# Queries' bias as a matmul, and the second normalisation on ScalarE, in a fused attention and mixture-of-experts block

**Profile.** One profiled execution on the slowest core, in us unless ns is written; L12 is line 12 of the kernel. 1 busy time (PEld: TensorE's weight loads), 2 busy tenths in 40 slices (PEclk: granted clock), 3 DMA queues, 4 the chain that ended last, 5 costly groups with the idle time before them and its releaser, 6 DMA issues.

```text
span 410.4 us, 10136 instructions
## 1 busy us (share of the span) xinstructions
PE 350.4 (85%) x3458; PEld 311.8 (76%) x3458; DVE 268.4 (65%) x689; ACT 194.9 (47%) x363; POOL 182.5 (44%) x258
## 2 busy tenths in 40 slices
PE   2748799978978895529999999999999999999990
PEld 1537687767767695427999889999999998999980
DVE  1689688888987989589654444444455556667730
ACT  2359988869786793023333233333333333323320
POOL 7436635474884787836022333333333322253331
PEclk9969886689686886558999999999999999999996
DMA  6999993000110121246233333333322222243212
GB/s 203 330 369 341 329 322 127 15 13 15 67 67 14 41 80 65 81 120 213 55 54 54 54 54 54 54 54 54 54 44 45 46 27 33 35 69 58 28 24 26
DMA packets 31143, 38.83 MB, mean 95 GB/s; under 512 B 3435, under 2 KB 27960, under 8 KB 31096
## 3 DMA queue, kind: packets, MB, share of 16 engines
q1 hardware_dynamic: 22856, 28.38, 21.6%
q0 software_dynamic: 7248, 9.72, 13.6%
q10 hardware_dynamic: 992, 0.09, 0.2%
HBM read 25.28 MB, written 12.90 MB: 93 GB/s over the span
## 4 chain that ended last, share of the span: by engine, by line
PE 69%; DVE 11%; ACT 6%; issue 5%; DMA 4%; POOL 2%; SPq 1%; POOLq 0%; DVEq 0%; ACTq 0%
PE pS L983 25%; PE pP L1001 24%; PE pO L832 5%; PE pP L823 4%; PE pT L898 2%; ACT W L732 2%; DMA prob<-in_v_b 2%; POOL token_rows L536 2%; DVE mx L1268 1%; PE pS L933 1%; PE pT L868 1%; PE pO L954 1%; DVE prob L1276 1%; PE pT L954 1%; DMA out<-rows,blk_tok 1%
## 5 line engine op out<-in xcount | busy, mean ns | idle before, releaser
L619 POOL DMA_INDIRECT out<-rows,blk_tok x39 | 62.5, 1602 | 148.9 <-ACT rows L757 127.4
L1001 PE MATMUL pP<-W 128*128 x936 | 105.8, 273 | 0.0
L1001 PEld LDWEIGHTS pP<-W 128*128 128x128 f16 x936 | 91.3, 98 | 10.4
L983 PE MATMUL pS<-probT,W 128*128 128x256 f16 x768 | 88.0, 275 | 0.1
L1513 DVE CAST W<-prob 128x512 f16<-128x512 f32 x78 | 33.7, 432 | 80.5 <-PE pP L1001 73.8
L983 PEld LDWEIGHTS pS<-probT,W 128*128 x768 | 75.8, 99 | 9.8 <-issue 0.5
L746 ACT ACTIVATE prob<-pS 128x512 f32<-128x512 f32 x78 | 46.6, 597 | 53.4 <-PE pS L983 53.4
L757 ACT ACTIVATE rows<-pP,blk_w 128x256 f32<-128x256 f32 x39 | 16.8, 472 | 88.6 <-PE pP L1001 88.6
L1515 DVE TENSOR_TENSOR W<-prob,W 128x512 f16<-128x512 f32 x78 | 54.1, 694 | 2.7
L604 POOL TENSOR_TENSOR W<-W 128x256 f16<-128x256 f32 x72 | 51.3, 741 | 7.5 <-ACT W L732 7.5
L832 PE MATMUL pO<-vbd,probT 128*128 128x51 f32 (+1 forms) x320 | 45.4, 296 | 0.0
(11 more groups left out here) (195 smaller groups left out, 427.8 us busy)
## 6 DMA issues: line engine op xcount, KB each, us to landing
W<-in_w SPq DMA_DIRECT2D x16, 1024.0 KB, 5.9
rows<-token_rows SPq DMA_DIRECT2D x39, 132.5 KB, 2.7
X<-in_x SPq DMA_DIRECT2D x4, 512.0 KB, 9.0
out<-X SPq DMA_DIRECT2D x16, 128.0 KB, 2.3
token_rows<-wqs SPq DMA_DIRECT2D x8, 132.5 KB
out<-rows,blk_tok POOLq DMA_INDIRECT x39, 4.2
token_rows<-rows,sloti POOLq DMA_INDIRECT x32, 2.8
prob<-in_wkT SPq DMA_DIRECT2D x1, 256.0 KB, 3.2
```

The costliest lines, as they stand in the source:

```text
L619: pool.indirect_dma_start(out=out[:, :], out_offset=bass.IndirectOffsetOnAxis(ap=blk_tok[:, n:n + 1], axis=0), in_=yb[:, i % 2, h, :], in_ ...
L983: mm = pe.matmul(hbank[s % NS][:, m * w:(m + 1) * w], w1c, xT[:, xp, k, :], start=(n == 0), stop=(n == 3 * KD - 1))
L1001: mm = pe.matmul(ybank[i % 2][:, h * D:(h + 1) * D], hidS[:, s % NS, hp, m * w + h * P:m * w + (h + 1) * P], We[:, at(e), 2 + f // (KF // ...
```

**Old kernel.**

| what | value |
|---|---|
| median of 3 runs | 414.1 us (412.55 to 417.54) |
| profiled execution, its own time | 412.41 us |
| span of its trace | 410.4 us |
| TensorE, busy | 350.4 us, 85% |
| VectorE, busy | 268.4 us, 65% |
| ScalarE, busy | 194.9 us, 47% |
| GpSimd, busy | 182.5 us, 44% |
| chain that ended last, TensorE's share of the span | 69% |
| chain that ended last, VectorE's and ScalarE's share | 11% and 6% |
| 100 to 125 us: VectorE, ScalarE, TensorE busy | 22.93, 20.95, 19.80 of 25 us |
| 100 to 125 us: mean granted clock of TensorE | 0.77 |

**Reference program.**

```python
x = x + tanh(g_xattn) * attention(layernorm(x), ctx, mask, q_w, q_b, k_w, k_b, v_w, v_b)
x = x + tanh(g_ffn) * moe(layernorm(x), gate_w, w1, w2)     # 8 experts, top 2

def attention(h, c, ...):            # 16 heads of 16
    q = split_heads(h @ q_w.T + q_b)
    k = split_heads(c @ k_w.T + k_b)
    v = split_heads(c @ v_w.T + v_b)
    scores = where(mask, -inf, einsum('bhqd,bhkd->bhqk', q, k) / sqrt(16))
    return einsum('bhqk,bhkd->bhqd', softmax(scores), v)

def layernorm(x):                    # eps = 1e-5
    return (x - mean(x)) / sqrt(var(x) + eps)
```

**Patch.** The bias of the queries is laid out as a row, scaled and divided by 32, and split by VectorE in the setup into three bfloat16 parts, each on 32 partitions (`qrow`). In the projection of each tile TensorE multiplies these 96 rows with ones first and adds the products of weights and rows to that, in the same accumulation. ScalarE and VectorE then make the high and the low part of the queries for both groups of heads with one operation each, without a bias. The second normalisation is made by ScalarE as `x * rstd + shift`, between its copy of `xnT` and its copies of the weights; GpSimd makes `shift = -mean * rstd` with two more operations. Two hunks that only declare semaphores are left out.

```diff
--- before.py
+++ after.py
@@ -158,11 +158,11 @@
         pairm = sb("pairm", [P, 2, 1], F32)
         chunkm = sb("chunkm", [P, NC, CH], F32)
         maskrow = sb("maskrow", [P, B, 1, LK], BF16)
-        qb = sb("qb", [P, NG], F32)
-        qb16 = sb("qb16", [P, NG], F32)
+        qrow = sb("qrow", [3 * 32, D], BF16)
         kb = sb("kb", [P, NG], F32)
         gains = sb("gains", [P, 4], F32)
         gffn = sb("gffn", [P, 1], F32)
+        qrest = rows[0:3 * 32, 2:4, 0:D]
         iota_i = rows[:, :, :].rearrange("p a d -> p (a d)")[:, 0:2 * NU].bitcast(I32).rearrange("p (s j) -> p s j", s=2)
         stat1 = xn2T[:, :, :].rearrange("p a d -> p (a d)")[:, 0:NT * 6].rearrange("p (t s) -> p t s", t=NT)
         mv1 = sb("mv1", [P, NT, 2], F32)
@@ -179,6 +179,8 @@
         mv2 = sb("mv2", [P, 2, 2], F32)
         ve2 = sb("ve2", [P, 2, 1], F32)
         rstd2 = sb("rstd2", [P, 2, 1], F32)
+        nmean2 = sb("nmean2", [P, 2, 1], F32)
+        shift2 = sb("shift2", [P, 2, 1], F32)
 
         logit = sb("logit", [P, NT, E], F32)
         rt = {n: sb("rt_" + n, [P, GT, E], F32) for n in
@@ -548,6 +554,10 @@
                     pool.tensor_scalar(ve2[:, a, :], mv2[:, a, 1:2], EPS, None, ALU.add).then_inc(ve2_done, 1)
                     pool.wait_ge(ve2_done, t + 1)
                     pool.tensor_tensor(rstd2[:, a, :], ve2[:, a, :], neghalf[:, 0:1], ALU.pow).then_inc(rstd2_done, 1)
+                    pool.tensor_scalar(nmean2[:, a, :], mv2[:, a, 0:1], -1.0, None, ALU.mult).then_inc(nmean2_done, 1)
+                    pool.wait_ge(rstd2_done, t + 1)
+                    pool.wait_ge(nmean2_done, t + 1)
+                    pool.tensor_tensor(shift2[:, a, :], nmean2[:, a, :], rstd2[:, a, :], ALU.mult).then_inc(shift2_done, 1)
 
             def scatter_while_last_tile(s, u, grp):
 
@@ -623,16 +633,15 @@
 
         @block.scalar
         def _(act):
-            act.dma_start(qb[:, :], q_b).then_inc(small_in, 16)
             act.dma_start(kb[:, :], k_b).then_inc(small_in, 16)
             act.dma_start(gains[:, 0:1], g_xattn.rearrange("(o d) -> o d", o=1).broadcast_to([P, 1])).then_inc(gains_in, 16)
             act.dma_start(gains[:, 1:2], g_ffn.rearrange("(o d) -> o d", o=1).broadcast_to([P, 1])).then_inc(gains_in, 16)
             act.dma_start(maski[:, :, :], mask.rearrange("(o b) k -> o b k", o=1).broadcast_to([P, B, LK])).then_inc(mask_in, 16)
+            act.dma_start(qrest[:, 0, :], q_b.rearrange("(o d) -> o d", o=1).broadcast_to([3 * 32, D])).then_inc(qb_in, 16)
             act.dma_start(gate[:, :, :], gate_w.rearrange("(k p) e -> p k e", p=P)).then_inc(gate_in, 16)
             act.wait_ge(gains_in, 32)
             act.activation(gains[:, 2:4], gains[:, 0:2], ACT.Tanh).then_inc(tanh_done, 1)
-            act.wait_ge(small_in, 32)
-            act.activation(qb16[:, :], qb[:, :], ACT.Copy, scale=QSCALE).then_inc(qb_done, 1)
+            act.wait_ge(small_in, 16)
             for g in range(NG):
                 act.wait_ge(k_ps, 1)
                 act.activation(kTf[:, g, :], pK[:, g * B * LK:(g + 1) * B * LK], ACT.Identity,
@@ -641,7 +650,6 @@
             act.activation(kTs[:, 0, :, :], kTf[:, :, :], ACT.Copy).then_inc(kT_hi, 1)
             act.wait_ge(wq_in, 16)
             act.activation(wqs[:, 0, :, :], wq[:, :, :], ACT.Copy, scale=QSCALE).then_inc(wq_hi, 1)
-            act.wait_ge(qb_done, 1)
 
             def normalise(t):
 
@@ -694,6 +702,16 @@
                         act.wait_ge(q_ps, t - 1)
                     act.activation(xnT[:, a, 0, :, :], pT[:, 0:KD * P].rearrange("p (k n) -> p k n", k=KD),
                                    ACT.Copy).then_inc(xnT_hi, 1)
+                t, a, r = s - 4, u % 2, (s - 4) % (2 * GT)
+                if live(t):
+                    act.wait_ge(shift2_done, t + 1)
+                    act.wait_ge(x1_done, t + 1)
+                    if t >= 2 * GT:
+
+                        act.wait_ge(xn2T_ps, t - 2 * GT + 1)
+                        act.wait_ge(rows_sent[t % GT], 32 * (t // GT - 1))
+                    act.activation(rows[:, r, 0:D], X[:, at(t), :].rearrange("p o d -> p (o d)"), ACT.Identity,
+                                   scale=rstd2[:, a, :], bias=shift2[:, a, :]).then_inc(xn2_ready, 1)
                 j = s - WS
                 if live(j):
                     act.wait_ge(w_in[j % 2], j * 8 + 16 - j % 2 * 8)
@@ -717,9 +735,7 @@
                     act.wait_ge(q_ps, t + 1)
                     if some(t - 1):
                         act.wait_ge(s_ps, t - 1)
-                    for g in range(NG):
-                        act.activation(qT[:, a, 0, g, :], pQ[:, g * P:(g + 1) * P], ACT.Identity,
-                                       bias=qb16[:, g:g + 1]).then_inc(q_hi, 1)
+                    act.activation(qT[:, a, 0, :, :], pQ.rearrange("p (g n) -> p g n", g=NG), ACT.Copy).then_inc(q_hi, 1)
                 if live(s + 1):
                     normalise(s + 1)
                 if grp is not None and grp < NT // GT - 2 and u == 1:
@@ -846,8 +862,8 @@
                     pe.wait_ge(xn2_ready, t + 1)
 
                     pe.wait_ge(xnT_lo, min(s, NT) if isinstance(s, int) else s)
-                    if some(NG * min(s, NT) if isinstance(s, int) else NG * s):
-                        pe.wait_ge(q_lo, NG * min(s, NT) if isinstance(s, int) else NG * s)
+                    if some(min(s, NT) if isinstance(s, int) else s):
+                        pe.wait_ge(q_lo, min(s, NT) if isinstance(s, int) else s)
                     for k in range(KD):
                         mm = pe.transpose(pT[:, k * P:(k + 1) * P], rows[:, r, k * P:(k + 1) * P], ident[:, :])
                     mm.then_inc(xn2T_ps, 1)
@@ -862,8 +878,8 @@
 
                     if some(t):
                         pe.wait_ge(xnT_lo, t)
-                    if some(NG * t):
-                        pe.wait_ge(q_lo, NG * t)
+                    if some(t):
+                        pe.wait_ge(q_lo, t)
                     for k in range(KD):
                         mm = pe.transpose(pT[:, k * P:(k + 1) * P], xn[:, a, k * P:(k + 1) * P], ident[:, :])
                     mm.then_inc(xnT_ps, 1)
@@ -892,11 +908,16 @@
                 t, a = s, u % 2
                 if live(t):
                     pe.wait_ge(xnT_lo, t + 1)
+                    if isinstance(t, int) and t == 0:
+                        pe.wait_ge(qb_done, 2)
+                        pe.wait_ge(const_made, CONSTS)
                     for g in range(NG):
+                        pe.matmul(pQ[:, g * P:(g + 1) * P], qrow[:, g * P:(g + 1) * P], ones[0:3 * 32, :],
+                                  start=True, stop=False)
                         for n, (ws, k, xp) in enumerate([(ws, k, xp) for k in range(KD)
                                                          for ws, xp in ((0, 0), (0, 1), (1, 0))]):
                             mm = pe.matmul(pQ[:, g * P:(g + 1) * P], wqs[:, ws, k, g * P:(g + 1) * P],
-                                           xnT[:, a, xp, k, :], start=(n == 0), stop=(n == 3 * KD - 1))
+                                           xnT[:, a, xp, k, :], start=False, stop=(n == 3 * KD - 1))
                     mm.then_inc(q_ps, 1)
                 if s == 0:
                     values_spread()
@@ -919,7 +940,7 @@
                     if isinstance(t, int) and t == 0:
                         pe.wait_ge(kbd_done, B * NG * 2)
                         pe.wait_ge(mask_done, 1)
-                    pe.wait_ge(q_lo, NG * (t + 1))
+                    pe.wait_ge(q_lo, t + 1)
 
                     if some(t * 2):
                         pe.wait_ge(shift_done, t * 2)
@@ -1037,6 +1058,20 @@
             dve.wait_ge(wq_hi, 1)
             dve.scalar_tensor_tensor(out=wqs[:, 1, :, :], in0=wq[:, :, :], scalar=QSCALE, in1=wqs[:, 0, :, :],
                                      op0=ALU.mult, op1=ALU.subtract).then_inc(wq_lo, 1)
+
+            dve.wait_ge(qb_in, 16)
+            dve.tensor_scalar(qrest[:, 0, :], qrest[:, 0, :], QSCALE / 32, None, ALU.mult).then_inc(qb_part, 1)
+            dve.wait_ge(qb_part, 1)
+            dve.tensor_copy(qrow[:, :], qrest[:, 0, :]).then_inc(qb_part, 1)
+            dve.wait_ge(qb_part, 2)
+            dve.tensor_tensor(qrest[:, 1, :], qrest[:, 0, :], qrow[:, :], ALU.subtract).then_inc(qb_part, 1)
+            dve.wait_ge(qb_part, 3)
+            dve.tensor_copy(qrow[32:64, :], qrest[32:64, 1, :]).then_inc(qb_done, 1)
+            dve.tensor_copy(qrow[64:96, :], qrest[64:96, 1, :]).then_inc(qb_part, 1)
+            dve.wait_ge(qb_part, 4)
+            dve.tensor_tensor(qrest[64:96, 0, :], qrest[64:96, 1, :], qrow[64:96, :], ALU.subtract).then_inc(qb_part, 1)
+            dve.wait_ge(qb_part, 5)
+            dve.tensor_copy(qrow[64:96, :], qrest[64:96, 0, :]).then_inc(qb_done, 1)
             dve.wait_ge(v_ps, 1)
             dve.wait_ge(const_made, CONSTS)
             for b in range(B):
@@ -1045,7 +1080,6 @@
             dve.wait_ge(tanh_done, 1)
```

(28 more changed lines are left out.)

**Estimate beforehand.** The prediction took no single engine to bound the attention stage, with waits passing between TensorE, ScalarE and VectorE. Its terms, -4 +1.3 +1.3 +0.7 +0.7 = 0, left the time hardly moved: 413.5 us, range 408.5 to 418.5 us.

**Outcome.** Change in run time: +2.6%.

The changed kernel takes 425.3 us (median of 4 runs, 421.6 to 429.4) against 414.4 us (median of 4 runs; the 414.1 us above is of three of them), a ratio of 1.0264 with a 95% interval of 1.0205 to 1.0323: slower by 11 us. The prediction was 413.5 us with a range to 418.5 us. The profiled execution took 421.59 us, the fastest of the four; its span is 419.8 us against 410.4 us.

A forecast was written before the change was run, and what follows sets the result against it.

The forecast's parts named there:

- The bounds: Attention tiles: waits pass from TensorE to ScalarE to VectorE, no engine rules; about a third paced by VectorE, a third by ScalarE.
- VectorE's relief: Attention tiles: VectorE does 0.75 us less for each tile; with about a third paced by it, 4 us gained.
- ScalarE's cost: Attention tiles: ScalarE does about 0.25 us more for each tile; with about a third paced by it, 1.3 us lost.
- The strongest way to the other side: Tiles: ScalarE paces most, 16 times 0.25 us, plus matmuls, setup, last tile; some 421 us with TensorE's clock falling.
- The setup: Ahead of the values' bias: seven new VectorE operations, 2.9 us at most, 1.7 us of it idle before; about 0.7 us lost.
- TensorE's added matmuls: Query projection of each tile: two more matmuls beside twelve, a sixth more of 8.1 us, 1.3 us lost.
- The last tile: End of the tiles: two more GpSimd operations and the slower normalisation stand in series, 0.7 us lost.
- GpSimd's shift: Last tile: two more GpSimd operations of 0.28 us each, counted within that tile's 0.7 us.

**Why the prediction was wrong.**

The main cause of the 11 us is that the tiles are paced through ScalarE's queue, and the change puts 0.60 us of normalisation for each tile into it, while the work that it takes from VectorE brings no gain that can be seen. With the normalisation put back on VectorE the kernel took 417.9 us in place of 425.3 us, the largest step of all: 7.4 us for 16 tiles, 0.46 us each. Adding 0.60 us of plain work to ScalarE in eleven tiles of that kernel brought it to 423.1 us: 5.2 us, 0.47 us each, with no relief of VectorE at all. The second cause is the setup: seven small VectorE operations hold up the first tile, and TensorE runs its first matmuls at half speed. Without the seven operations the changed kernel took 420.9 us. With the kernel before and these operations alone it was 419.7 us against 414.1 us. That the operations delay the first tile is shown; that they also bring the half speed is likely but not shown for the changed kernel.

- **The bounds.** The prediction took the tiles to be paced by TensorE, ScalarE and VectorE in turn, a third by VectorE and a third by ScalarE. That step failed. With the normalisation on ScalarE the stretch from the first to the last exponential was 133.8 to 138.0 us in five profiles; with it on VectorE and ScalarE not given other work, 129.0 to 131.4 us in four. Six of these nine had TensorE at nearly the same granted clock in that stretch as the kernel with plain work added (0.79 to 0.82), and among them the two groups still lie apart. VectorE's relief was predicted at 4 us gained; in its place VectorE's wait for the attention's values grew from 8.6 to 18.1 us. VectorE was busier than ScalarE over the tiles before (111.8 against 107.0 us of 130.3), so the share of busy time doesn't name the engine that paces. That VectorE had time to spare is read from its grown wait and from the equal price of 0.46 and 0.47 us a tile; no kernel had work added to VectorE, so it isn't shown by a run of its own.
- **ScalarE's cost.** It was predicted at 0.25 us more for each tile, paid in a third of them, 1.3 us. The size for a tile was right: 0.595 us more and about 0.34 us less. The share paid was not: of 6.6 us of plain work added to ScalarE in eleven tiles, 5.8 us were paid between the first and the last exponential. In the changed kernel's own profile, against the one with the bias's part alone, it is 133.8 - 129.0 = 4.8 us, for 14 normalisations or 8.3 us of work in that stretch; the share thus lies well above a third in both, but not at one value. The strongest way to the other side in the prediction, ScalarE pacing most tiles for some 421 us with TensorE's clock falling too, was right in its mechanism for the tiles; what it left out was the size of the setup's loss, 5.9 us where it had 0.7 us. The Trainium skill, Perfetto Trace Analysis, section Tensor Engine Instruction (MATMUL, LD_WEIGHTS), states that ScalarE, VectorE and GpSimd take their instructions strictly in order. The trace agrees: in the changed kernel's chain ScalarE makes the normalisation at 117.07 us and behind it the weight copies (117.58 and 118.52 us), the exponential (119.56 us) and the queries' copy (120.59 us), one after the other.
- **The setup.** It was predicted at 0.7 us, from at most 2.9 us of operations less 1.7 us of idle time of VectorE, though these bounds give 1.2 us. That step failed in size. The first exponential came 5.9 us later in the changed kernel, 0.5 us later once the seven operations were gone. The operations took 2.97 us, near the bound, and the idle time took in about as much as was thought: without them VectorE waited 1.43 us ahead of the values' bias, with them not at all. The first projection began 2.4 us later (17.91 against 15.51 us): 0.6 us of that were there without the operations too (16.14 us), where TensorE also began on the values 1.0 us later, and 1.8 us came with the operations. What the prediction's sum didn't have, and only its way to the other side named without a price for the setup, is TensorE's speed. From the first projection to the first exponential it took 12.4 to 12.5 us in the three profiles that had the full speed, 16.05 to 16.07 us in the five at half speed, the changed kernel among them, and 14.6 and 15.4 us in two that lost it on the way. That is 3.5 to 3.7 us, the rest of the 5.9 us. With the seven operations alone, TensorE had the full speed ahead of its wait of 2.58 us (transposes in 0.41 us) and half of it behind; with eight useless matmuls in that wait it kept it, the first exponential came at 31.71 us and the kernel took 421.5 us. In the changed kernel itself the transposes ahead of the wait were slow already (0.63 us), and the kernel with only the normalisation moved, whose setup is that of before, had the half speed too. So a part of these 3.5 us may be chance.
- **TensorE's added matmuls.** They were predicted at 1.3 us. With the bias as a matmul, and the merged operations with it, but the normalisation on VectorE, the tiles took 1.3 us less than before (129.0 us). So the matmuls and the merged operations together cost nothing that shows; what the matmuls cost by themselves was not measured.
- **The last tile.** It was predicted at 0.7 us. From the last exponential to the experts' first matmul there was no loss (26.66 against 26.81 us).
- **GpSimd's shift.** It was priced only at the last tile. It brought the most visible new wait, 11.7 us of ScalarE. That wait is not the cause: ScalarE waiting 16.5 us for the shift without the normalisation's work cost 0.4 us between the exponentials, and 419.0 against 417.9 us in time.

The two parts don't add up to the same numbers everywhere. The profiled execution was the fastest of its four, and its tiles took 133.8 us, while three kernels with the same normalisation took 137 to 138 us. That is why the setup looks the larger part in that profile (5.9 of 9.4 us) and the normalisation in the medians (7.4 against 4.4 us). The traces show what goes with the 3 to 4 us between kernels with the same normalisation. In the three long ones TensorE had a granted clock of 0.74 to 0.76 between the two exponentials and was busy for 117.2 to 119.9 us; in the changed kernel it had 0.81 and 110.9 us, while ScalarE was busy for the same 110 us there as in two of the three. So TensorE ran at its lower speed for more of the time. Whether that lengthened the tiles or the longer waits brought it stays open. It also stays open how often a kernel starts at the lower speed by chance: one profile with an unchanged setup did.

**What to carry to other kernels.**

What it costs to move work between two engines of nearly equal busy share was decided here by whose queue the loop passes through, not by who is busier. A cheap way to know is to add the operation's duration to the engine that is to take it, without any wait; the same on the engine that is to be relieved, which was not done here, would tell what the relief is worth. A new wait in the profile, even one of 11 us on the chain, is a suspect and not a proof until it is reproduced alone. Small operations in a setup are to be priced by the moment at which TensorE gets its next work, and by the speed at which it will then run.

**What the runs showed of the hardware.**

TensorE's speed at the start depended in part on whether it was kept busy. In the kernel before with the setup's operations added, it was at full speed ahead of 2.58 us of waiting and at half speed behind; in the changed kernel with eight extra matmuls and 0.92 us of waiting it stayed at full speed. All six kernels with the seven operations and no extra matmuls had lost or never had the full speed in the spread of the values (3.7 to 4.5 us for it, at full speed 2.43 us). Of the three without them two had it; the third was slow with the same wait of 1.03 us as the kernel before, so being kept busy ahead of the projection is not all. The Trainium skill, TensorE: Matmul & The Clock Gate, section What's actually happening, says that "the default state is throttled, and activity releases the throttle"; these two kernels agree, with twelve matmuls in 1.46 us behind the wait and, where it was filled, two times six in 0.50 us.

The record of the clock didn't show this in the changed kernel. TensorE by windows there (us, busy us (x), granted clock, DMA share, GB/s):

```profile
14.00:20.00 6.00, 3.57 (x22) 1.00 1.04 367
20.00:26.00 6.00, 5.07 (x29) 1.00 0.98 329
```

The granted clock is 1.00 where twenty matmuls take 4.54 us; the kernel with the setup's operations alone ran the same kind of matmuls as slowly at a recorded 0.50, that is 1.2 GHz. The same page, section Seeing it yourself, says that these events were seen to be unreliable; the two lines agree. At the start of these programs the durations of equal matmuls told the speed each time, and the recorded clock did so in some profiles only.
